# Two adaLN layers: layer 1's maxima in a ring of three, its operands handed on to the attention, and the modulation inside layer 0's projection

## The chip, the cores and the metric

The kernel runs on one core of a Trainium2 chip. The metric is the device time of one execution in microseconds. Five engines work side by side, each with its own instruction queue: PE (TensorE, matmuls out of SBUF into PSUM), DVE (VectorE), ACT (ScalarE), POOL (GpSimd) and SP (SyncE, which here issues the DMAs). They order themselves by semaphores only. The profile also gives the TensorE clock that was granted: 1.00 is 2.4 GHz, 0.50 is 1.2 GHz.

## The reference

Input x is 8 batches of 512 tokens of 256 features. Two layers follow one another. In each, a small vector per batch gives six modulation vectors (shift, scale and gate for the attention, the same for the feed-forward):

```python
mod = silu(c) @ wmod                      # (8, 6 * 256), for each of two layers
h = layernorm(x) * (1 + scale) + shift
x = x + gate * attention(h)               # gates are kept at least 0.25 from zero
h = layernorm(x) * (1 + scale2) + shift2
x = x + gate2 * feed_forward(h)
```

Layer 0's attention has 32 heads on 8 key heads and sees all keys. Layer 1's has 16 heads on 4 key heads, unit-length q and k after rotation, and a window of 32 keys back:

```python
scores = einsum('bhqd,bhkd->bhqk', q, k)
scores = where((row >= col) & (row - col < 32), scores, -1e30)
out = einsum('bhqk,bhkd->bqhd', softmax(scores), v) @ Wo.T
```

The feed-forwards (a gated one with a Hadamard transform in layer 0, a mixture of experts in layer 1) are not touched by the change.

## The kernel before, in words

The kernel is a sequence of phases; between two of them all engines meet at a barrier (`end_phase`). x stays in SBUF, features on the partitions, two tiles of 128 (DT = 2) by 4096 tokens. A batch is S = 512 tokens or QT = 4 query tiles of P = 128. q, k, v, the maxima ("shift") and the attention's output go from phase to phase through DRAM.

**Modulation** (lines 132 to 199). SP loads the condition, both layers' weights (1.5 MB each), two constant matrices and all of x (4 MB). PE multiplies 96 times (line 173), VectorE copies the product and applies 1 + scale and the bound of the gates in 13 linked instructions. SP waits for all of x before the phase ends.

**Projection** (`phase_project`, line 287, once per layer). Per batch: mean by PE (line 224), centring by VectorE (231), square by ScalarE (237), variance by PE (243), standard deviation, its inverse, and its spread over rows by PE (261), scaling by VectorE (267), then the shift and scale of the modulation by ScalarE (272). Then the q projection (422), the k and v projection (430), rotation on VectorE, and a split of each float32 value into three bf16 parts by ScalarE and GpSimd, which SP stores. Batches overlap: a list `one(b, u)` on each engine names the order of its steps. Layer 0's also clears operand rows on GpSimd for its attention.

**Maxima of layer 1** (`phase_max`, line 794). For each batch and each of L.G = 4 groups of L.R = 4 heads there are QT = 4 score tiles, 16 a batch. A tile is eight matmuls on PE into one of two PSUM buffers (RING = 2): for each head the mask (line 861) and q times k (862), 160 keys wide, or 128 for the first query tile. VectorE reduces each tile to its maxima (897). After a batch PE turns the maxima so that heads lie on the partitions (889), VectorE negates them and splits them into three bf16 parts (910 to 920), and only then goes on to the next batch. SP stores the parts, and then loads the operands of the batch after next (`load_operands`, 12 DMAs of q and k parts). Before its first load SP waits until GpSimd has cleared the operands' spare rows (789).

**Attention of layer 1** (`phase_attend1`, line 1279). It has operand buffers of its own, clears them again, and loads everything anew. Per group PE makes the scores of the keys of a query's own tile (1328, 1331) and of the tile before it (1335, 1338), three rows of each operand subtracting the maximum; ScalarE takes the exponential (1391, 1394); PE multiplies by v (1350, 1354); VectorE copies the result out of PSUM (1404); SP stores it. PE makes a group's scores ahead of the values of the group before. On SP's queue (`attend_transfers`) stand, in this order for each batch: the 13 loads of the batch after next, once the scores of the batch that holds their buffers are done; then for each group the store of its output, the load of v for the group after next, a wait for the store's landing.

Of the kernel before, what the change touches and what calls it, by code (L numbers as in the profile page):

```python
# [131 lines left out]
def phase_modulation(k, ins):  # L132
    nc = k.nc
    with ExitStack() as phase:
        sb, ps = alloc(nc, phase)
        cond = sb("mod_cond", [P, 2, DT, B])
        cond_silu = sb("mod_cond_silu", [P, 2, DT, B])
        wmod = sb("mod_wmod", [P, 2, DT, 6 * D])
        sign = sb("mod_sign", [P, 2, DT, B])
        mag = sb("mod_mag", [P, 2, DT, B])  # L140
        ps_mod = ps("mod_ps", [P, 2, 6 * DT, B])
        s_cond, s_wmod, s_const = k.sem("mod_cond_in"), k.sem("mod_wmod_in"), k.sem("mod_const_in")
        s_x, s_silu, s_mm = k.sem("x_in"), k.sem("mod_silu"), k.sem("mod_product")
        s_dve = k.sem("mod_dve")
        with nc.Block() as block:
            @block.sync
            def _(sp):
                sp.dma_start(cond[:, :, :, :], ins["condT"]).then_inc(s_cond, 16)
                for l in range(2):
                    sp.dma_start(wmod[:, l, :, :], ins["wmod"][:, l, :, :]).then_inc(s_wmod, 16)  # L150
                sp.dma_start(k.ident[:, :], ins["ident"]).then_inc(s_const, 16)
                sp.dma_start(k.mean_of[:, :], ins["mean_of"]).then_inc(s_const, 16)
                sp.dma_start(k.x[:, :, :], ins["xT"]).then_inc(s_x, 16)
                sp.wait_ge(s_const, 32)
                sp.wait_ge(s_x, 16)

            @block.gpsimd
            def _(pool):
                pool.memset(k.eps[:, :], LN_EPS)

            @block.scalar
            def _(act):
                act.wait_ge(s_cond, 16)
                act.activation(cond_silu[:, :, :, :], cond[:, :, :, :], ACT.Silu).then_inc(s_silu, 1)

            @block.tensor
            def _(pe):
                pe.wait_ge(s_silu, 1)
                pe.wait_ge(s_wmod, 32)
                for l in range(2):  # L170
                    for m in range(6 * DT):
                        for c in range(DT):
                            mm = pe.matmul(ps_mod[:, l, m, :], wmod[:, l, c, m * P:(m + 1) * P],
                                           cond_silu[:, l, c, :], start=(c == 0), stop=(c == DT - 1))
                mm.then_inc(s_mm, 1)

            @block.vector
            def _(dve):
                n = [0]

                def link(ins_):

                    n[0] += 1
                    ins_.then_inc(s_dve, 1)
                    dve.wait_ge(s_dve, n[0])

                dve.wait_ge(s_mm, 1)
                link(dve.tensor_copy(k.mod[:, :, :, :], ps_mod[:, :, :, :]))
                for chunk in (CA, CB):
                    v = k.mod[:, :, chunk * DT:(chunk + 1) * DT, :]  # L190
                    link(dve.tensor_scalar(v, v, 1.0, None, ALU.add))
                for chunk in (GA, GB):
                    v = k.mod[:, :, chunk * DT:(chunk + 1) * DT, :]
                    link(dve.tensor_scalar(mag[:, :, :, :], v, -1.0, 0.25, ALU.mult, ALU.max))
                    link(dve.tensor_tensor(mag[:, :, :, :], mag[:, :, :, :], v, ALU.max))
                    link(dve.tensor_scalar(sign[:, :, :, :], v, 0.0, 2.0, ALU.is_ge, ALU.mult))
                    link(dve.tensor_scalar(sign[:, :, :, :], sign[:, :, :, :], -1.0, None, ALU.add))
                    link(dve.tensor_tensor(v, sign[:, :, :, :], mag[:, :, :, :], ALU.mult))


# [86 lines left out]
def phase_project(k, L, ins, qs, ks, vs, ops=None):  # L287
# [8 lines left out]
    with ExitStack() as phase:  # L296
# [37 lines left out]
        norm = Norm(k, pre + "ln", sb, ps, L.n, SA, CA, RING)  # L334

# [19 lines left out]
        with nc.Block() as block:  # L355
            @block.sync
            def _(sp):
                for dst, name in ((wq, "wq"), (wkv, "wkv")):
                    sp.dma_start(dst[:, :, :], ins[f"{name}{L.n}"]).then_inc(s_w, 16)
# [43 lines left out]
                if ops:  # L403
                    sp.dma_start(ops.identb[:, :], ins["identb"]).then_inc(s_ops, 16)
                    sp.wait_ge(s_ops, 16)
# [4 lines left out]
                for u in range(2):  # L410
                    sp.wait_ge(s_out[u][0], 16 * QSTORES * (B // 2) + 16)
                    sp.wait_ge(s_out[u][1], 16 * KSTORES * (B // 2) + 16)
                    sp.wait_ge(s_vout[u], 16 * (B // 2) + 16)

            @block.tensor
            def _(pe):
                def product_q(b, u, t):
# [44 lines left out]
                def one(b, u, _):  # L462
# [11 lines left out]
                    if exists(b + 2):  # L474
                        norm.pe_mean(pe, b + 2, u)
# [11 lines left out]
                norm.pe_mean(pe, 0, 0)  # L487
                norm.pe_mean(pe, 1, 1)
                norm.pe_var(pe, 0, 0)
                norm.pe_spread(pe, 0, 0)  # L490
                pe.wait_ge(s_w, 32)
                if unit:
                    pe.wait_ge(s_tables, 16 * TABLES)
                rounds(pe, one)

            @block.vector
            def _(dve):
# [73 lines left out]
                norm.dve_centre(dve, 1, 1)  # L571
                norm.dve_invert(dve, 0)
                norm.dve_scale(dve, 0, 0)
                dve.wait_ge(s_tables, 16 * TABLES)
                rounds(dve, one)

            @block.scalar
            def _(act):
# [112 lines left out]

                norm.act_square(act, 0, 0)
                norm.act_std(act, 0, 0)
                norm.act_shift(act, 0, lambda c: h[:, 0, c, :], 0)
# [14 lines left out]
            def _(pool):  # L709
                for u in range(2):  # L710
                    pool.memset(vpad[u][:, :, :, :], 0.0).then_inc(s_ones, 1)
# [58 lines left out]


def load_operands(L, sp, qs, ks, qx, kx, b, sem):

    step, rows = len(L.pairs), len(L.pairs) * L.HD
    for r, (qp, kp) in enumerate(L.pairs):
        sp.dma_start(qx[r:rows:step, :, :].rearrange("d h n -> d (h n)"),
                     qs[ds(b, 1), qp, :, :, :].rearrange("o d h n -> (o d) (h n)")).then_inc(sem, 16)
        sp.dma_start(kx[r:rows:step, :, :].rearrange("d g n -> d (g n)"),
                     ks[ds(b, 1), kp, :, :, :].rearrange("o d g n -> (o d) (g n)")).then_inc(sem, 16)


def clear_spare_rows(L, pool, qx, kx, sem):

    n = 0
    if len(L.pairs) * L.HD < SHIFT:
        pool.memset(qx[64:SHIFT, :, :], 0.0).then_inc(sem, 1)
        pool.memset(kx[64:SHIFT, :, :], 0.0).then_inc(sem, 1)
        n = 2
    pool.memset(kx[SHIFT:ROWS, :, :], 1.0).then_inc(sem, 1)
    return n + 1  # L790

def phase_max(k, L, ins, qs, ks, shift):

    nc, windowed = k.nc, L.n == 1
    pre = f"max{L.n}_"
    with ExitStack() as phase:
        sb, ps = alloc(nc, phase)
        qx = [sb(pre + f"qx{u}", [P, L.H, S], BF16) for u in range(2)]  # L800
        kx = [sb(pre + f"kx{u}", [P, L.G, S], BF16) for u in range(2)]
        top = sb(pre + "top", [P, QT, L.H])
        neg, rest = sb(pre + "neg", [L.H, S]), sb(pre + "rest", [L.H, S])
        parts = sb(pre + "parts", [L.H, PARTS, S], BF16)
        RING = 2


        ps_s = [ps(pre + f"ps{n}", [P, L.R, SPAN] if windowed else [P, 2, S]) for n in range(RING)]
        ps_t = ps(pre + "ps_t", [L.H, QT, P])
        s_in = [k.sem(pre + f"in{u}") for u in range(2)]  # L810
        s_clear, s_mask = k.sem(pre + "clear"), k.sem(pre + "mask_in")
        s_score, s_top, s_turned = k.sem(pre + "score"), k.sem(pre + "top"), k.sem(pre + "turned")
        s_neg, s_chain, s_parts, s_out, s_pfree = (k.sem(pre + n) for n in ("neg", "chain", "parts", "out", "pfree"))
        GROUP = QT if windowed else L.R * QT // 2
        PER = L.G * GROUP
        DMAS = 2 * len(L.pairs)
        CHAIN = 3
        if windowed:
            mask = sb(pre + "mask", [P, WIN + P], BF16)
            identb = sb(pre + "identb", [P, P], BF16)  # L820

        with nc.Block() as block:
            @block.gpsimd
            def _(pool):
                for u in range(2):
# [98 lines left out]
def attend_transfers(L, sp, dram, qx, kx, v, o, s_in, s_v, s_oout, s_o, s_ofree, s_score, steps):  # L924
# [14 lines left out]
    def group(n, w, half, more):  # L939
# [4 lines left out]
        if more:  # L944
            load_v(n + 2, w)
# [1638 lines left out]
```

## Time and profile before

| | us |
|---|---|
| Three runs: median (lowest to highest) | 2846.69 (2841.16 to 2848.28) |
| Profiled execution: time | 2836.09 |
| Profiled execution: span, first to last instruction | 2834.3 |
| PE busy in the span | 2339.2 (83%) |
| DVE, ACT, POOL busy | 1518.1, 1271.7, 823.8 |
| Mean granted TensorE clock | 0.91 |

The span is what the profile sees of the profiled execution, 1.8 us less than its time. Busy shares are means over stages of different kinds, so what a change in one stage is worth is read from that stage's own rows: the stretch it takes, what each engine does in it, and what ended the wait of the engine that was late.

### The profile page before, as it was taken

The numbers are of one execution on the slowest core, as the hardware profiler recorded it, in microseconds if no ns is written. First come the engines' busy times: TensorE is split into PE (matmuls) and PEld (weight loads), VectorE is DVE, ScalarE is ACT, GpSimd is POOL, SyncE is SP. The second block draws the span as 40 slices with busy tenths as digits, with TensorE's granted clock in tenths as the row PEclk, the third lists the DMA queues.
The fourth block names the chain that finished last, engine by engine and source line by source line (L and its number), as shares of the span: only waits on it lengthen the run. The fifth ranks groups of instructions, "written<-read, shape, count | busy, mean of one in ns | idle before, by whom it ended". The sixth has DMA issues, their size and how long they took to land. (4 is left out here: it accounts for less than half of the span.)

```text
span 2834.3 us, 50656 instructions
## 1 busy us (share of the span) xinstructions
PE 2339.2 (83%) x16592; PEld 1567.0 (55%) x16592; DVE 1518.1 (54%) x1881; ACT 1271.7 (45%) x2261; POOL 823.8 (29%) x1037
## 2 busy tenths in 40 slices
PE   7858888888887599998957576696998799999961
PEld 5412222222223377776645365565775799999961
DVE  2858888888883433324647511242432455565534
ACT  1538888888883234333510054212453343343410
POOL 1810101010010222223720000002650566565656
PEclk8969999999999799999978787785999899999985
DMA  3731111111113100001243344340120222222114
GB/s 127 219 97 59 59 58 59 58 59 57 63 54 94 46 1 0 0 1 39 88 121 99 90 131 141 124 171 33 41 78 29 76 81 74 77 98 88 46 56 148
DMA packets 148471, 215.44 MB, mean 76 GB/s; under 512 B 25416, under 2 KB 106344, under 8 KB 143720
## 3 DMA queue, kind: packets, MB, share of 16 engines
q1 hardware_dynamic: 142208, 197.00, 22.1%
q0 software_dynamic: 6144, 16.79, 1.9%
q8 instruction: 82, 1.34, 0.2%
q14 instruction: 37, 0.30, 0.0%
HBM read 123.40 MB, written 89.52 MB: 75 GB/s over the span
## 5 line engine op out<-in xcount | busy, mean ns | idle before, releaser
L1275 DVE TENSOR_REDUCE att_top<-att_ps_m 128x2 f32<-128x1024 f32 x512 | 603.1, 1221 | 114.1 <-PE att_ps_m L1114 114.1
L1249 ACT ACTIVATE att_prob<-att_ps_s 128x512 f32<-128x512 f32 x1024 | 528.8, 602 | 106.9 <-PE att_ps_s L1130 106.8
L1130 PE MATMUL att_ps_s<-att_qx,att_kx 51*128 51x512 bf16 x1024 | 293.6, 382 | 79.5 <-ACT att_prob L1249 79.5
L2283 POOL TENSOR_TENSOR exp_hid_low<-exp_hid,exp_hid_high 128x256 fp32r<-128x256 f32 x320 | 242.6, 778 | 205.5 <-DVE exp_hid_high L2320 205.5
L1141 PE MATMUL att_ps_o<-att_prob,att_v 128*32 128x512 f32 x2048 | 273.6, 606 | 0.1
L2320 DVE CAST exp_hid_high<-exp_hid 128x256 fp32r<-128x256 f32 x320 | 193.2, 621 | 91.5 <-ACT exp_hid L2253 90.4
L1114 PE MATMUL att_ps_m<-att_kx,att_qx 48*128 48x512 bf16 x1024 | 201.3, 390 | 27.3 <-DMA att_v<-v_rows 20.2
L1130 PEld LDWEIGHTS att_ps_s<-att_qx,att_kx 51*128 51x128 bf16 x1024 | 78.7, 94 | 244.9 <-ACT att_prob L1249 210.9
L1046 POOL TENSOR_TENSOR att_neg<-att_zero,att_top 128x16 f32<-128x16 f32 x64 | 14.2, 222 | 627.2 <-DVE att_top L1275 627.2
L2253 ACT ACTIVATE exp_hid<-exp_ps_h,exp_b 128x256 f32<-128x256 f32 x320 | 152.2, 476 | 70.3 <-PE exp_ps_h L128 70.1
L126 PE MATMUL exp_ps_h<-exp_x_low,exp_w_high 128*128 128x256 f32 x640 | 182.2, 285 | 0.0
L127 PE MATMUL exp_ps_h<-exp_x_high,exp_w_low 128*128 128x256 f32 x640 | 182.1, 284 | 0.0
L128 PE MATMUL exp_ps_h<-exp_x_high,exp_w_high 128*128 128x256 f32 x640 | 181.9, 284 | 0.0
L127 PE MATMUL exp_ps_y<-exp_w_high,exp_hid_low 128*128 128x256 f32 x640 | 180.8, 283 | 0.0
L128 PE MATMUL exp_ps_y<-exp_w_high,exp_hid_high 128*128 128x256 f32 x640 | 180.7, 282 | 0.0
L126 PE MATMUL exp_ps_y<-exp_w_low,exp_hid_high 128*128 128x256 f32 x640 | 180.6, 282 | 0.0
L1114 PEld LDWEIGHTS att_ps_m<-att_kx,att_qx 48*128 48x128 bf16 x1024 | 50.0, 94 | 216.4 <-issue 154.8
L1668 POOL TENSOR_TENSOR ffn_hid_low<-ffn_hid,ffn_hid_high 128x512 fp32r<-128x512 f32 x64 | 84.0, 1313 | 223.9 <-ACT ffn_hid_high L1637 223.9
L861 PE MATMUL max_ps<-max_mask,max_identb 128*128 128x160 bf16 (+1 forms) x512 | 103.6, 257 | 54.0 <-DMA max_kx<-k_parts 25.9
L1685 DVE TENSOR_TENSOR ffn_hid<-ffn_gate,ffn_ps_l 128x512 f32<-128x512 f32 x64 | 44.0, 688 | 172.0 <-ACT ffn_gate L1634 157.8
L1391 ACT ACT_TABLE_LOAD x16 | 20.5, 1283 | 246.0 <-DVEq L1398 178.9
L897 DVE TENSOR_REDUCE max_top<-max_ps 128x640 f32 (+1 forms) x128 | 100.3, 791 | 49.6 <-PE max_ps L862 45.1
(288 smaller groups left out, 5244.9 us busy)
## 6 DMA issues: line engine op xcount, KB each, us to landing
o_rows<-att_o SPq DMA_DIRECT2D x96, 256.0 KB, 2.1
exp_w<-in_exp_w SPq DMA_DIRECT2D x16, 1024.0 KB
att_qx<-q_parts SPq DMA_DIRECT2D x128, 96.0 KB
max_qx<-q_parts SPq DMA_DIRECT2D x48, 256.0 KB
att_qx<-q_parts SPq DMA_DIRECT2D x48, 256.0 KB
expert_rows<-row_zero SPq DMA_DIRECT2D x42, 256.0 KB, 3.0
exp_rows<-expert_rows SPq DMA_DIRECT2D x42, 256.0 KB
expert_out<-exp_y SPq DMA_DIRECT2D x40, 256.0 KB
```

Of the source, the lines that this page charges most:

```text
L126: pe.matmul(dst, lhs[0], rhs[1], start=start, stop=False)
L127: pe.matmul(dst, lhs[1], rhs[0], start=False, stop=False)
L128: return pe.matmul(dst, lhs[0], rhs[0], start=False, stop=stop)
L861: pe.matmul(dst, identb[:, :], mask[:, skip:WIN + P], start=True, stop=False)
L1114: mm = pe.matmul(ps_m[m % RING][:, h, :], qx[u][lo:lo + ROWS_K, j, q * P:(q + 1) * P], kx[u][lo:lo + ROWS_K, :], start=True, stop=True)
L1130: pe.matmul(ps_s[bank(kt, i)][:, :], kx[u][lo:lo + ROWS_S, kt * P:(kt + 1) * P], qx[u][lo:lo + ROWS_S, jj, :], start=True, stop=True).then ...
L1141: mm = pe.matmul(ps_o[VW * j:VW * (j + 1), :], v[u][:, kt, :], prob[:, kt % 2, j, :], start=(kt == 0), stop=(kt == QT - 1))
L1249: act.activation(prob[:, kt % 2, HEADS[h], :], ps_s[bank(kt, h)][:, :], ACT.Exp, scale=SCALE).then_inc(s_prob, 1)
L1275: dve.tensor_reduce(top[w][:, :, m:m + 1], ps_m[m % RING][:, :, :], AX.X, ALU.max).then_inc(s_top, 1)
L2253: act.activation(hid[f % KEEP][:, :], ps_h[f % KEEP][:, 0:BLOCK], ACT.Gelu, bias=b1[u][:, f:f + 1]).then_inc(s_hid, 1)
L2283: pool.tensor_tensor(hid2[v][1][:, f, :], hid[f % KEEP][:, :], hid2[v][0][:, f, :].bitcast(FP32), ALU.subtract).then_inc(s_hid_low, 1)
L2320: dve.tensor_copy(hid2[v][0][:, f, :], hid[f % KEEP][:, :]).then_inc(s_hid_high, 1)
```

## The change

It has three parts.

1. **Modulation.** The phase is gone; `Modulation` is a set of steps that layer 0's projection calls. SP loads, in this order: condition, constants, batch 0 of x, layer 0's modulation weights, batch 1 of x, projection weights and tables, the other six batches of x, layer 1's modulation weights. PE makes batch 0's mean, then layer 0's 48 products, then goes on with batch 0's variance; layer 1's 48 products come after all rounds, and so do the gates on VectorE.
2. **Maxima.** `phase_max1` has a ring of three PSUM buffers; the batch's turning borrows one of them after the fourth tile of the next batch. ScalarE negates and rounds, GpSimd subtracts, VectorE only reduces. SP's loads come before the store, and wait for no clearing. In the last batches SP also loads the attention's masks, v and shift.
3. **Attention.** Operands (`Operands1`) live through both phases. The attention takes the last two batches first, from the buffers they are in. v comes by batch, with q, k and shift in one load of 14 DMAs, which waits until the values of the batch that holds the buffers are done. The output has four buffers. ScalarE waits for values to be done (`s_pv`), not for their copy (`s_o`).

```diff
+class Modulation:
+    def pe_products(self, pe, l):
+        pe.wait_ge(self.s_silu, 1)
+        pe.wait_ge(self.s_wmod[l], 16)
+        for m in range(6 * DT):
+            for c in range(DT):
+                mm = pe.matmul(self.ps[l][:, m, :], self.wmod[:, l, c, m * P:(m + 1) * P],
+                               self.silu[:, l, c, :], start=(c == 0), stop=(c == DT - 1))
+        mm.then_inc(self.s_mm, 1)
...
+        dve.wait_ge(self.s_mm, l + 1)
+        link(dve.tensor_copy(self.k.mod[:, l, :, :], self.ps[l][:, :, :]))
+        for chunk in (CA, CB):
+            link(dve.tensor_scalar(rows(chunk), rows(chunk), 1.0, None, ALU.add))
+        dve.sem_inc(self.s_done, 1)
...
+                if first:
+                    mod.sp_cond(sp)
+                    sp.dma_start(k.mean_of[:, :], ins["mean_of"]).then_inc(s_const, 16)
+                    sp.dma_start(k.ident[:, :], ins["ident"]).then_inc(s_const, 16)
+                    load_x(0)
+                    mod.sp_weights(sp, 0)
+                    load_x(1)
                 for dst, name in ((wq, "wq"), (wkv, "wkv")):
...
+                if first:
+                    for b in range(2, B):
+                        load_x(b)
+                    mod.sp_weights(sp, 1)
...
+                mean(0, 0)
+                if first:
+                    mod.pe_products(pe, 0)
+                else:
+                    mean(1, 1)
                 norm.pe_var(pe, 0, 0)
                 norm.pe_spread(pe, 0, 0)
+                if first:
+                    mean(1, 1)
...
                 rounds(pe, one)
+                if first:
+                    mod.pe_products(pe, 1)
...
+                if first:
+                    norm.dve_invert(dve, 0)
+                    norm.dve_scale(dve, 0, 0)
+                    mod.dve_finish(dve, 0)
+                    norm.dve_centre(dve, 1, 1)
...
                 rounds(dve, one)
+                if first:
+                    mod.dve_gates(dve, 0)
+                    mod.dve_finish(dve, 1)
+                    mod.dve_gates(dve, 1)
...
                 norm.act_std(act, 0, 0)
+                if first:
+                    act.wait_ge(mod.s_done, 1)
                 norm.act_shift(act, 0, lambda c: h[:, 0, c, :], 0)
...
+def phase_max1(k, ops, ins, qs, ks, vs, shift):
...
+        RING = 3
+        TILES = L.G * QT
+        EARLY = 4
...
+                def split(b, u):
+                    pool.wait_ge(s_part1, b + 1)
+                    wait(pool, s_parts, b)
+                    pool.tensor_tensor(rest[:, :], neg[:, :], parts[u][:, 0, :], ALU.subtract).then_inc(s_rest, 1)
+                    pool.wait_ge(s_part2, b + 1)
+                    pool.tensor_tensor(parts[u][:, 2, :], rest[:, :], parts[u][:, 1, :], ALU.subtract).then_inc(s_parts, 1)
...
+                with sp.Fori(0, B // 2 - 1) as i:
+                    for u in range(2):
+                        b = 2 * i + u
+                        sp.wait_ge(s_score, TILES * b + TILES)
+                        ops.load(sp, qs, ks, b + 2, u, s_in[u])
+                        store(b, u)
+                for u in range(2):
+                    ops.load_v(sp, vs, LAST + u, u, s_next)
+                for u in range(2):
+                    store(LAST + u, u)
+                    sp.wait_ge(s_out[u], 16 * (B // 2))
+                    ops.load_shift(sp, shift, LAST + u, u, s_next)
+                sp.wait_ge(s_next, 16 * 6)
...
+                def tile(b, u, t):
+                    g, q = t // QT, t % QT
+                    banks = ps_s[(t if t < EARLY else t + 1) % RING]
+                    if t < 3:
+                        wait(pe, s_top, TILES * b if t else TILES * b - 1)
+                    elif t < EARLY:
+                        pe.wait_ge(s_top, TILES * b + t - 2)
+                    elif t < EARLY + 2:
+                        pe.wait_ge(s_top, TILES * b + t - 1)
+                    elif t == EARLY + 2:
+                        wait(pe, s_neg, b)
+                    else:
+                        pe.wait_ge(s_top, TILES * b + t - 2)
...
+                def batch_tiles(b, u, i, before):
+                    for t in range(TILES):
+                        if t == 0:
+                            pe.wait_ge(s_in[u], 16 * ops.LOADS * i + 16 * ops.LOADS)
+                        if t == EARLY and before:
+                            turn(b - 1, 1 - u, 2)
+                        tile(b, u, t)
...
+                    act.activation(neg[:, :], ps_s[EARLY % RING][0:L.H, 0:2, :].rearrange("h a n -> h (a n)"),
+                                   ACT.Identity, scale=-1.0).then_inc(s_neg, 1)
...
+                    act.copy(parts[u][:, 0, :], neg[:, :]).then_inc(s_part1, 1)
+                    act.wait_ge(s_rest, b + 1)
+                    act.copy(parts[u][:, 1, :], rest[:, :]).then_inc(s_part2, 1)
...
+def phase_attend1(k, ops, ins, qs, ks, vs, shift, oscr):
...
+                def load(b, u):
+                    ops.load_v(sp, vs, b, u, s_in[u])
+                    ops.load_shift(sp, shift, b, u, s_in[u])
+                    ops.load(sp, qs, ks, b, u, s_in[u])
...
+                def stores(p, b):
+
+                    for g in range(L.G):
+                        sp.wait_ge(s_o, L.G * p + g + 3)
+                        sp.dma_start(oscr[ds(L.G * b + g, 1), :, :].rearrange("o p n -> p (o n)"),
+                                     o[:, g, :]).then_inc(s_oout[g], 16)
...
+                stores(0, B - 2)
+                sp.wait_ge(s_pv, L.G + 2)
+                load(0, 0)
+                stores(1, B - 1)
+                with sp.Fori(1, B // 2 - 1) as i:
+                    for u in range(2):
+                        p = 2 * i + u
+                        sp.wait_ge(s_pv, L.G * p + 2)
+                        load(p - 1, 1 - u)
+                        stores(p, p - 2)
...
+                def run(p, u, follow):
                     for g in range(L.G):
                         if g + 1 < L.G:
...
+                            scores(L.G * p + g + 1, g + 1, u)
+                        elif follow:
+                            follow()
+                            scores(L.G * p + L.G, 0, 1 - u)
+                        values(L.G * p + g, g, u)
...
-                        act.wait_ge(s_o, n + 1)
+                        act.wait_ge(s_pv, n + 1)
...
-                        dve.wait_ge(s_pv, n + 1)
-                        dve.wait_ge(s_ofree, n + 1)
-                        dve.tensor_copy(o[:, w, :], ps_o[w][:, :]).then_inc(s_o, 1)
...
+                        dve.wait_ge(s_pv, n + 3)
+                        dve.wait_ge(s_oout[g], 16 * p + 16)
+                        dve.tensor_copy(o[:, g, :], ps_o[g % 2][:, :]).then_inc(s_o, 1)
```

## Rows read from the trace of the kernel before

**Rows 1.** The page's first line.
```profile
span 2834.3 us, 50656 instructions
```

**Rows 2.** Stretches: length, busy us of PE, PEld, DVE, ACT, POOL, granted clock, DMA.
```profile
1454.50:1612.00 157.50, 114.93 (x1056) 84.74 (x1056) 123.28 (x168) 0.00 (x0) 0.00 (x0) 0.85 0.32 87
1612.00:1629.00 17.00, 0.00 (x0) 0.03 (x1) 0.00 (x0) 1.28 (x1) 3.55 (x2) 0.50 0.70 175
1629.00:1803.30 174.30, 129.06 (x2848) 103.92 (x2848) 21.48 (x32) 93.99 (x111) 0.00 (x0) 0.81 0.47 135
```

**Rows 3.** Timeline of the start: start, duration, engine, line, operation, count, idle before.
```profile
11.38 20.62 PE L173 MATMUL mod_ps<-mod_cond_silu,mod_wmod 128*128 128x8 f32 x96 [11.38 <-DMA mod_wmod<-in_wmod]
...
42.24 1.88 PE L243 MATMUL prj_ln_ps<-mean_of,prj_ln_squared 128*128 128x1 f32 x16
...
49.53 3.75 PE L422 MATMUL prj_ps_q<-prj_h,prj_wq 128*128 128x512 f32 x4 [2.96 <-ACT prj_h L272]
```

**Rows 4.** VectorE's timeline in the maxima.
```profile
1490.48 0.68 DVE L910 TENSOR_SCALAR max_neg<-max_ps_t 16x512 f32<-16x512 f32 x1 [0.77 <-PE max_ps_t L889]
...
1493.56 1.42 DVE L897 TENSOR_REDUCE max_top<-max_ps 128x512 f32 x2
...
1509.97 0.68 DVE L910 TENSOR_SCALAR max_neg<-max_ps_t 16x512 f32<-16x512 f32 x1 [0.77 <-PE max_ps_t L889]
```

**Rows 5.** Busy time in one group of the attention, from copy to copy.
```profile
1643.45:1646.98 3.53, 3.53 (x90) 2.91 (x89) 0.69 (x1) 2.73 (x3) 0.00 (x0) 1.00 0.29 98
```

**Rows 6.** SP's queue in the attention: issues of DMAs.
```profile
1623.89 0.46 SPq L932 DMA_DIRECT2D att_qx<-shift  x1
...
1674.83 0.56 SPq L776 DMA_DIRECT2D att_qx<-q_parts  x1
...
1682.89 0.29 SPq L932 DMA_DIRECT2D att_qx<-shift  x1
...
1699.32 0.57 SPq L776 DMA_DIRECT2D att_qx<-q_parts  x1
```

**Rows 7.** Timeline of the end of layer 0's projection: PE and SP.
```profile
143.53 1.12 PE L437 MATMUL prj_ps_v<-ident,prj_vT 128*128 128x128 f32 x4 [8.35 <-ACT prj_vT L616]
...
154.44 3.48 SPq L393 DMA_DIRECT2D k_parts<-prj_parts_k  x3
```

**Rows 8.** Timeline of the start of the maxima.
```profile
1438.75 3.54 POOL L789 MEMSET max_kx<- 3x2048 bf16 x2 [4.00 <-POOLq L97]
...
1450.26 0.59 SPq L778 DMA_DIRECT2D max_kx<-k_parts  x1
...
1454.47 0.28 PE L861 MATMUL max_ps<-max_mask,max_identb 128*128 128x128 bf16 x1 [25.85 <-DMA max_kx<-k_parts]
```

**Rows 9.** PE's timeline over two score tiles that did not wait.
```profile
1481.68 0.23 PE L861 MATMUL max_ps<-max_mask,max_identb 128*128 128x128 bf16 x1 [0.41 <-DVE max_top L897]
...
1482.25 0.23 PE L862 MATMUL max_ps<-max_kx,max_qx 96*128 x1
1482.37 0.24 PE L861 MATMUL max_ps<-max_mask,max_identb 128*128 128x160 bf16 x1
```

**Rows 10.** Durations by tile (min/median/max ns): small steps, additions, reductions.
```profile
L587 ACT CAST prj_parts_k<-prj_rot_k x16: 601/612/614, 70.2 to 1429.5; 64x512 bf16<-64x512 f32 x16
L726 POOL TENSOR_TENSOR prj_rest_k<-prj_rot_k,prj_parts_k x16: 1144/1148/1158, 70.8 to 1431.7; 64x512 f32<-64x512 f32 x16
L353 DVE TENSOR_TENSOR prj_rot_k<-prj_rot_k,prj_rot_sin_k x8: 1562/2039/4811, 67.5 to 137.3; 64x512 f32<-64x512 f32 x8
...
L1275 DVE TENSOR_REDUCE att_top<-att_ps_m x512: 1214/1218/1227, 165.5 to 858.1; 128x2 f32<-128x1024 f32 x171
```

**Rows 11.** SP's queue at the end of the maxima.
```profile
1609.50 0.33 SPq L832 DMA_DIRECT2D shift<-max_parts  x1
```

**Rows 12.** Busy time by microsecond about a wait of the attention.
```profile
1683.00:1684.00 1.00, 0.00 (x0) 0.00 (x0) 0.00 (x0) 0.00 (x0) 0.00 (x0) 0.65 1.21 266
...
1693.00:1694.00 1.00, 1.00 (x16) 0.68 (x14) 0.00 (x0) 0.71 (x2) 0.00 (x0) 0.73 0.25 62
```

More of the change, by code:

```diff
@@ L128, in halves_product @@
     return pe.matmul(dst, lhs[0], rhs[0], start=False, stop=stop)
[L132 to L198, printed above, removed]
@@ L334, in phase_project @@
         norm = Norm(k, pre + "ln", sb, ps, L.n, SA, CA, RING)
+        first = L.n == 0
+        if first:
+            mod = Modulation(k, ins, sb, ps)
+            s_xin, s_const, s_eps = [k.sem(f"x_in{n}") for n in range(3)], k.sem("const_in"), k.sem("eps")
         def exists(b):
@@ L413, in _, with mean @@
                     sp.wait_ge(s_vout[u], 16 * (B // 2) + 16)
+                if ops:
+                    sp.wait_ge(s_ops, 16)
             @block.tensor
             def _(pe):
+                def mean(b, u):
+                    if first and isinstance(b, int) and b <= 2:
+                        pe.wait_ge(s_xin[b], 16 * (B - 2) if b == 2 else 16)
+                    norm.pe_mean(pe, b, u)
                 def product_q(b, u, t):
@@ L709, in _ @@
             def _(pool):
+                if first:
+                    pool.memset(k.eps[:, :], LN_EPS).then_inc(s_eps, 1)
                 for u in range(2):
@@ L1275, in _, with __init__, load, load_v @@
                             dve.tensor_reduce(top[w][:, :, m:m + 1], ps_m[m % RING][:, :, :], AX.X, ALU.max).then_inc(s_top, 1)
-def phase_attend1(k, ins, qs, ks, vs, shift, oscr):
+class Operands1:
+    def __init__(self, k, sb):
+        self.qx = [sb(f"att1_qx{u}", [P, L1.H, S], BF16) for u in range(2)]
+        self.kx = [sb(f"att1_kx{u}", [P, L1.G, S], BF16) for u in range(2)]
+        self.v = [sb(f"att1_v{u}", [P, L1.G, QT * VW]) for u in range(2)]
+        self.mask_q, self.mask_own = sb("att1_mask_q", [P, WIN + P], BF16), sb("att1_mask_own", [P, S], BF16)
+        self.mask_prev = sb("att1_mask_prev", [P, L1.R * (QT - 1) * WIN], BF16)
+        self.identb = sb("att1_identb", [P, P], BF16)
+    LOADS = 2 * len(L1.pairs)
+    def load(self, sp, qs, ks, b, u, sem):
+        step, rows = len(L1.pairs), len(L1.pairs) * L1.HD
+        for r, (qp, kp) in enumerate(L1.pairs):
+            sp.dma_start(self.qx[u][r:rows:step, :, :].rearrange("d h n -> d (h n)"),
+                         qs[ds(b, 1), qp, :, :, :].rearrange("o d h n -> (o d) (h n)")).then_inc(sem, 16)
+            sp.dma_start(self.kx[u][r:rows:step, :, :].rearrange("d g n -> d (g n)"),
+                         ks[ds(b, 1), kp, :, :, :].rearrange("o d g n -> (o d) (g n)")).then_inc(sem, 16)
+    def load_v(self, sp, vs, b, u, sem):
+        sp.dma_start(self.v[u][:, :, :], vs[ds(L1.G * b, L1.G), :, :].rearrange("g p n -> p g n")).then_inc(sem, 16)
+    def load_shift(self, sp, shift, b, u, sem):
+        sp.dma_start(self.qx[u][SHIFT:ROWS, :, :],
+                     shift[ds(b, 1), :, :, :].rearrange("o q h n -> (o q) h n")).then_inc(sem, 16)
@@ L1299, in phase_attend1 @@
         s_in = [k.sem(f"att1_in{u}") for u in range(2)]
-        s_v = [k.sem(f"att1_v_in{u}") for u in range(2)]
-        s_oout = [k.sem(f"att1_o_out{u}") for u in range(2)]
-        s_clear, s_score, s_prob, s_mask = (k.sem("att1_" + n) for n in ("clear", "score", "prob", "mask_in"))
-        s_pv, s_o, s_ofree = (k.sem("att1_" + n) for n in ("pv", "o", "o_free"))
-        DMAS = 2 * len(L.pairs) + 1
+        s_oout = [k.sem(f"att1_o_out{g}") for g in range(L.G)]
+        s_score, s_prob, s_pv, s_o = (k.sem("att1_" + n) for n in ("score", "prob", "pv", "o"))
@@ L1334, in scores @@
                     pe.wait_ge(s_prob, STEPS * n + 3)
-                    pe.matmul(ps_prev[:, :, :], identb[:, :], mask_prev[:, :], start=True, stop=False)
+                    pe.matmul(ps_prev[:, :, :], identb[:, :], ops.mask_prev[:, :], start=True, stop=False)
                     for q in range(NP):
```

404 lines of the change are left out of this document (181 added, 223 removed).

## The prediction

> **What bounds the kernel now.** The profiled execution has a span of 2834.3 us [rows 1] and a time of 2836.1 us; the median of the three runs shown is 2846.7 us, 10.6 us above it. I make the sum against 2836.1 us and move it at the end. I read the stages first, as busy time by stretch: besides the start the change touches only the maxima of layer 1 (1454.5 to 1612) and its attention (1612 to 1803.3). No engine is the bound there. VectorE is busy 123 of 157.5 us in the maxima, PE 129 of 174.3 us in the attention, and for 17 us ahead of it nobody computes [rows 2]. So I then asked the timelines what ends the idle stretches.
>
> At the start, PE multiplies by the modulation weights from 11.38 to 32.0 us, and the first q projection starts at 49.53 us [rows 3]. In the maxima a batch takes some 19.5 us (1490.48 to 1509.97): 16 reductions, then five VectorE instructions that split the maxima, up to 1493.56, during which no bank comes free for PE [rows 4]. In the attention a group of four heads takes 3.53 us while its operands are there, with PE busy all of it [rows 5]. A batch of four such groups takes 24.5 us, though (1674.83 to 1699.32), not 14.1. The rest is PE waiting for values: their transfer stands on SP's queue behind 13 loads of the next batch, issued from 1674.83 to 1683.2 [rows 6].
>
> **The start.** What goes is the modulation as a stage of its own. Ahead of the first product there stand now 2.2 MB (constants, one batch of x, one layer's weights); before, PE waited until 11.38 us for both layers' weights, 3 MB [rows 3]. That puts the products between 8.5 us (in proportion to the bytes) and 15.1 us (data no earlier, and four matmuls of the first mean ahead of them, 3.75 us like those of the q projection). I take 10.5. Half of the 96 products, at 20.62/96 = 0.215 us each, take 10.3 us: 20.8. From the first variance matmul to the first q projection it was 49.53 - 42.24 = 7.3 us [rows 3]; I add 1.5 us for VectorE's three modulation steps, which now stand between scaling and shift, and for variance at the lower clock: 29.6. That would gain 19.9; I take **19.5**, with 15 and 25 as ends. Batch 1's centring waits behind those VectorE steps too, but its square follows batch 0's shift on ScalarE in both kernels.
>
> Moved to the end: layer 1's 48 products, 10.3 us after PE's last transposes (143.53 + 1.12), to 155.0 in the old time, and some 3 us of small VectorE steps: 158. SP issues its last stores until 154.44 + 3.48 = 157.9 and must see them land [rows 7]. I cost this at nothing; the stores are its cover, and without them it would be 3 us. The late x batches and weights (4.6 MB) stand on SP behind the tables and long ahead of the first q store: no cost.
>
> **Maxima.** SP no longer waits for GpSimd's 3.5 us of clearing before it loads. Gain **3.5**. PE still starts 3.6 us after the first batch's last load was issued (1450.26 + 0.59 to 1454.47) [rows 8].
>
> Per batch: with a ring of three the slower of PE and VectorE sets the pace. PE's unhindered tiles start 0.69 us apart [rows 9]; two ready tiles take VectorE 1.42 us, 0.71 each [rows 4]. Sixteen are 11.4 us; PE's four turning matmuls, now inside the next batch, and the bank lent to them add some 0.8: 12.2. Loads have a batch's time: 12 issues at 0.67 us [rows 6] and 2 to 3.6 us of landing, 10 to 11.6: they just fit. The first batch starts at the lower clock: 14.0. The splitting goes to ScalarE and GpSimd beside the next batch's tiles; it holds only tile 6's bank, which its first step frees. At 0.61 us for a ScalarE and 1.15 for a GpSimd step [rows 10] the chain is 0.7 + 3 x 0.61 + 2 x 1.15 + handovers = 5.4 us, and only the last batch's is open. The section: 14.0 + 7 x 12.2 + 5.4 = 104.8 us, against 1609.5 - 1454.5 = 155.0 [rows 8, 11]. Gain **50.2**; ends 35 (14.3 a batch) and 56 (11.4).
>
> **Handover.** From the last store at 1609.50 to the first score at 1629.0 it was 19.5 us: operands were loaded anew [rows 2, 11]. Now masks, values and the last two batches' operands are there. The store's landing and the meeting of the engines take 2.5, as before (1609.50 to 1612), one load of the shift some 3: 5.5. Gain **14.0**, 12 to 15.
>
> **Attention.** Two batches run from what is loaded: the first takes about 18 us (lower clock, filling), the second like those after it. The last takes 14.1. For six of them a wait ends last: the next batch's operands are loaded into buffers that the batch before frees with its last values. SP first issues that batch's last store (copy 0.69 us [rows 5] and issue, 1.0), then 14 loads at 0.67 us (12 took 1674.83 to 1682.89 [rows 6]): 10.7 us. Landing takes 3 to 3.6 more. PE wants the data after three groups, 10.6 us. So it waits 3.0 to 3.7 and then has the batch's last group before it, 3.53: 17.2 to 17.9, plus what the clock costs. In this trace it had fallen to its lower level by 1684, with PE idle, and was back at the upper by 1694 [rows 12]; a shorter wait may escape that or not: 0 to 2.5 us. I take 18.0; ends 16.2 (landing 2 us, no fall) and 20.4. That ScalarE waits no longer for VectorE's copy gives nothing, as PE is the pace. VectorE's new wait is for a store a batch old. The section: 18 + 6 x 18.0 + 14.1 = 140.1 us against 174.3. Gain **34.2**; 20 to 45.
>
> The bytes of one such load, 2.5 MB with the store, are near what the queue moves: 266 GB/s at a busy share of 1.21 [rows 12], so 9.4 us, just inside the issue time. The Trainium skill, DMA: Bandwidth & Descriptors, section Specifications, gives some 27 GiB/s for each engine. By that figure sixteen of them would move those bytes in an estimated 5.7 us, and the attention would gain the 45 of the upper end; the row, with less at a share over 1, doesn't bear this out.
>
> **Sum.** 19.5 + 3.5 + 50.2 + 14.0 + 34.2 = 121.4; 2836.1 - 121.4 = 2714.7 us, or 2725.3 from the median. I take 2720.
>
> **Rivals.**
> (a) Loads land later than I think. At the attention's start the shift's issue ended at 1624.35 and PE began at 1629.0, 4.65 us later [rows 2, 6]. With 4.65, and 2.8 for the clock each time, a batch takes 10.7 + 4.65 + 3.53 + 2.8 = 21.7: 22 us back, 2742. For it: the queue is nearly full. Against: there a second batch's loads followed behind, here stores.
> (b) The good ends together: 16.2 us a batch and 25 us at the start: 2704.
> (c) GpSimd's subtractions hold VectorE up. In the first projection an addition of two SBUF operands on VectorE took 1.56 to 4.81 us, its length changing from batch to batch, beside a busy GpSimd. Two subtractions of 1.15 us in each of eight batches: 18 us back, 2738. Against: all 512 reductions out of PSUM in layer 0 took 1.214 to 1.227 us, though GpSimd worked beside some [rows 10]. The Trainium skill, SBUF — State Buffer, section Who interferes with whom, has the port that the two share held for a whole instruction, with tensor_reduce exempt; the trace agrees with the exemption.
> (d) The move at the start brings little, because x and weights land as late as before: 14 us back, 2734.
> (e) Slower: PE stays at its lower clock through both sections because waits keep cutting its work. Tiles then take 2 x 0.57 us (1481.68 to 1482.25 [rows 9]), 18.2 a batch and 151 in all; groups take 7.06, 234 in all. That gains 4 and loses 60, with 37 gained elsewhere: 2855. It decides once the granted clock of the attention is under about 0.55; it was 0.81 with longer waits [rows 2].
>
> **How the numbers follow.** Forecast 0.57, (a) 0.18, (b) 0.15, (c) 0.03, (d) 0.05, (e) 0.02. The range, 2692 to 2748, takes in (a) to (d) from either baseline. About 0.3% (8.5 us) is what a measurement can tell from no change. Only (e) is slower, and something between (d) and (e) would be the same: faster 0.97, same 0.01, slower 0.02.
>
> **What would show it.** First q projection near 30 us, and layer 1's products done before SP's last store lands. In the maxima 12.2 us a batch, hardly a wait of VectorE, no split on it. First score some 5.5 us after the last shift store. In the attention no wait for values but one of some 3 us a batch for the batch's operands, and batches of 18 us. Wrong would be: waits for loads inside the maxima, reductions stretched beside GpSimd, or a granted clock in the attention below 0.8.

## The result, and the profile after

Median 2730.7 us (2718.3 to 2735.3, four runs) against 2844.2 us for the kernel before on the same chip: a ratio of 0.9593, 95% interval 0.9557 to 0.9629. The forecast was 2720. The profiled execution took 2733.1 us, with a span of 2731.3 us against 2834.3 [rows 1].

The stages first. Busy time by stretch of the changed kernel (the columns are those of [rows 2]): the maxima, the handover, the attention.

```profile
1430.80:1532.50 101.70, 88.02 (x1056) 72.80 (x1056) 92.49 (x128) 14.57 (x24) 18.31 (x16) 0.97 0.55 143
1532.50:1538.40 5.90, 0.00 (x1) 0.03 (x2) 0.00 (x0) 0.00 (x0) 0.01 (x1) 0.50 0.08 17
1538.40:1692.60 154.20, 128.72 (x2848) 102.96 (x2848) 22.13 (x32) 95.56 (x112) 0.00 (x0) 0.86 0.53 142
```

Laid beside [rows 2], VectorE's 123 us have become 92, nearly the length of the maxima. In the attention PE has the same 129 us of work but now in 154, not 174, with a granted clock of 0.86 instead of 0.81.

| part (from its first to its last mark) | before, us | after, us | gain | forecast |
|---|---|---|---|---|
| start, to the first score of layer 0's attention | 164.9 | 140.7 | 24.2 | 19.5 |
| from SP's last store of layer 1's projection to the first tile of the maxima | 19.7 | 17.0 | 2.7 | 3.5 |
| maxima, to the last store of shifts | 155.0 | 101.75 | 53.3 | 50.2 |
| handover, to the first score | 19.5 | 5.9 | 13.6 | 14.0 |
| attention, to the last copy | 174.3 | 153.5 | 20.8 | 34.2 |
| all that the change does not touch | | | -11.6 | 0 |

The touched parts gained 114.6 us, near the 113.6 between the medians. The two traces differ by 103.0, because untouched stages took 11.6 us longer in this execution. Of these, 6.6 us lie between the second out-projection and the experts, where six traces of this study took 390 to 404 us for the same instructions, with granted clocks of 0.88 down to 0.84: chance. The other 5.0 I take for chance as well, which isn't shown.

Timeline of the changed kernel, PE, VectorE and SP, from the start to the end of layer 0's projection ([rows 3] and [rows 7] before).

```profile
6.40 3.43 PE L219 MATMUL prj_ln_ps<-x,mean_of 128*128 128x512 f32 x4 [6.40 <-DMA x<-in_xT]
11.11 8.85 PE L162 MATMUL mod_ps<-mod_cond_silu,mod_wmod 128*128 128x8 f32 x48 [1.28 <-DMA mod_wmod<-in_wmod]
19.81 3.55 PE L238 MATMUL prj_ln_ps<-mean_of,prj_ln_squared 128*128 128x1 f32 x16
...
30.95 1.95 PE L441 MATMUL prj_ps_q<-prj_h,prj_wq 128*128 128x512 f32 x4 [0.58 <-ACT prj_h L267]
...
118.61 1.12 PE L456 MATMUL prj_ps_v<-ident,prj_vT 128*128 128x128 f32 x4 [8.35 <-ACT prj_vT L654]
119.51 10.25 PE L162 MATMUL mod_ps<-mod_cond_silu,mod_wmod 128*128 128x8 f32 x48
...
129.52 3.46 SPq L406 DMA_DIRECT2D k_parts<-prj_parts_k  x3
...
132.59 0.17 DVE L194 TENSOR_TENSOR mod<-mod_sign,mod_mag 128x16 f32<-128x16 f32 x1
...
140.72 1.04 PE L960 MATMUL att_ps_m<-att_kx,att_qx 48*128 48x512 bf16 x4 [10.96 <-DMA att_v<-v_rows]
```

The first q projection starts at 30.95, not 49.53 us, and its four matmuls take 1.95 instead of 3.75 us: it starts at the upper clock. VectorE's last step on layer 1's modulation ends at 132.76, SP's last issue at 132.98.

Timeline of the changed kernel, SP and PE, in the maxima and the attention: two stores of shifts a batch apart, the last one, and then one round of the attention ([rows 6] and [rows 11] before).

```profile
1487.08 0.33 SPq L1203 DMA_DIRECT2D shift<-max_parts  x1
...
1498.98 0.34 SPq L1203 DMA_DIRECT2D shift<-max_parts  x1
...
1532.54 0.34 SPq L1203 DMA_DIRECT2D shift<-max_parts  x1
...
1538.40 0.58 PE L1375 MATMUL att_ps_own<-att_mask_own,att_identb 128*128 128x512 bf16 x1 [10.24 <-ACTq L1431]
...
1570.63 0.61 PE L1375 MATMUL att_ps_own<-att_mask_own,att_identb 128*128 128x512 bf16 x1 [3.51 <-DMA att_kx<-k_parts]
...
1574.79 1.08 PE L1397 MATMUL att_ps_o<-att_own,att_v 128*32 128x128 f32 x16
...
1578.19 0.41 SPq L1149 DMA_DIRECT2D att_v<-v_rows  x1
...
1587.50 1.18 SPq L1145 DMA_DIRECT2D att_kx<-k_parts  x1
...
1591.10 0.61 PE L1375 MATMUL att_ps_own<-att_mask_own,att_identb 128*128 128x512 bf16 x1 [3.85 <-DMA att_kx<-k_parts]
```

A batch of maxima takes 11.9 us here (11.8 in the mean of six). This round of the attention takes 20.5 us: scores 4.16 (to 1574.79), values, copy and store 3.4 (to 1578.19), the load's issue 10.5 (to 1588.68), landing 2.4, which is counted from the last issue's end to PE's start. Issue and landing differ from load to load, 8.9 to 10.5 and 2.4 to 5.0 us, and a short issue goes with a late landing: together they take 12.7 to 13.3 us in the first five of the six loads and 14.3 in the last. SP and PE, two rounds later:

```profile
1619.68 0.41 SPq L1149 DMA_DIRECT2D att_v<-v_rows  x1
...
1628.04 0.54 SPq L1145 DMA_DIRECT2D att_kx<-k_parts  x1
...
1632.37 0.60 PE L1375 MATMUL att_ps_own<-att_mask_own,att_identb 128*128 128x512 bf16 x1 [3.81 <-DMA att_kx<-k_parts]
```

PE's waits in the attention, by what ended them:

```profile
PE att_ps_own L1375 <- DMA att_kx<-k_parts: 24.6, 6, 5.2
```

Six waits, 4.1 us in the mean, all for operands and none for values.

### The profile page after: what moved, and what is told of

Its sections match the earlier page's. It is cut to its first block and busy times, and to the rows that moved or that the text cites. A ratio compares the mean times of both kernels' runs of the same rounds, so it can differ in the third digit from the quotient of the medians.

```text
span 2731.3 us, 49387 instructions
## 1 busy us (share of the span) xinstructions
PE 2319.8 (85%) x16592; PEld 1562.6 (57%) x16592; DVE 1490.8 (55%) x1854; ACT 1286.1 (47%) x2285; POOL 838.1 (31%) x1051
## 3 DMA queue, kind: packets, MB, share of 16 engines
q1 hardware_dynamic: 142944, 193.04, 22.7%
## 5 line engine op out<-in xcount | busy, mean ns | idle before, releaser
L2294 ACT ACTIVATE exp_adapter<-exp_ps_a 128x256 f32<-128x256 f32 x40 | 15.3, 383 | 246.1 <-DVE exp_y L2377 215.6
L128 PEld LDWEIGHTS exp_ps_h<-exp_x_high,exp_w_high 128*128 128x128 f32 x640 | 125.3, 196 | 0.0
L126 PEld LDWEIGHTS exp_ps_h<-exp_x_low,exp_w_high 128*128 128x128 f32 x640 | 125.0, 195 | 0.0
```

What stands on the lines that cost most here:

```text
L126: pe.matmul(dst, lhs[0], rhs[1], start=start, stop=False)
L128: return pe.matmul(dst, lhs[0], rhs[0], start=False, stop=stop)
```

## The experiments

Each edit is shown in short; its semaphores and loops are left out.

**Loads triggered earlier** (early_loads). q, k and shift are free to be overwritten once the last scores of a batch are done; only v must wait for the last values.

```diff
-    sp.wait_ge(s_pv, L.G * p + 2); load(p - 1, 1 - u)    # v, shift, q, k
-    stores(p, p - 2)                                     # four groups
+    store(p, b, 0); store(p, b, 1)
+    sp.wait_ge(s_score, STEPS * L.G * p + STEPS * L.G)
+    ops.load_shift(sp, shift, p, u, s_in[u]); ops.load(sp, qs, ks, p, u, s_in[u])
+    store(p, b, 2); store(p, b, 3)
+    sp.wait_ge(s_pv, L.G * p + L.G + 2); ops.load_v(sp, vs, p, u, s_vin[u])
```

> Base: the changed kernel. In its attention SP waits for a batch's last values before it loads q, k, shift and v of the batch two places on. Here q, k and shift are loaded once the batch's last scores are done, and only v waits for its last values. Theory (PE's wait in each batch comes from when the load is triggered, not from how long it takes): the load, 10.5 us of issue and 2.4 of landing in the changed kernel, now has a group of values and four groups, 15.8 us, so PE's six waits of 3.5 to 5.2 us go, with the lower clock behind each: batches of 14.1 instead of 20.8 us, attention 113 instead of 153 us, time about 2691. Rival (the queue is the bound: 2.5 MB a batch need longer than 14 us): waits of 1 to 3 us stay, batches of 16 to 17 us, attention near 130, time about 2708.

Measured: 2695.4 us (ratio to before 0.9485, 0.9458 to 0.9512), 35 us below the changed kernel. Busy time over its attention, and PE's waits there:

```profile
1537.00:1652.60 115.60, 109.49 (x2817) 94.03 (x2848) 22.13 (x32) 94.89 (x112) 0.00 (x0) 0.99 0.64 190
```
```profile
PE att_ps_own L1378 <- ACTq L1433: 10.7, 1, 10.7
PE att_ps_own L1378 <- issue: 4.6, 29, 0.2
```

No wait for operands is left (10.7 us is the handover), the clock is 0.99, and the attention takes 114.5 us. The theory holds: the wait came from the trigger. The queue carries a load of 2.3 MB and a batch's four stores, 1.0 MB, in each 14.1 us, so it is no bound at this pace.

**Half the bytes, as many issues** (half_bytes).

```diff
-    ops.load(sp, qs, ks, b, u, s_in[u])
+    ops.load(sp, qs, ks, b, u, s_in[u], 2)     # heads 0:H/2 and groups 0:G/2 of each part
```

> Base: the changed kernel. In the attention each of the twelve q and k transfers of a batch moves only the first half of its heads, so half of the scores use old operands; number and order of the issues are as before. Theory (the load takes as long as SP takes to issue it, some 0.63 us for each of 14 transfers, and then a landing): little changes, PE's wait shrinks by at most 1.5 us, batches stay at 19.3 to 20.8 us. Rival (the queue's bytes set it, 2.5 MB a batch with the stores; now 1.5): the load of 12.9 us from first issue to PE's start shrinks to about 10, batches near 17.5 us.

Measured: rounds of 20.40, 20.14, 17.42, 15.87 and 17.10 us, and an attention of 138.9 us instead of 153.5; neither number fits all rounds. PE's timeline has the reason. The rows are the first recorded scores after a wait, the wait in brackets; the mask's matmul ahead of each has no record in this trace, and 0.4 us of a bracket at the lower level, 0.2 at the upper, are its own:

```profile
1588.48 0.63 PE L1379 MATMUL att_ps_own<-att_qx,att_kx 99*128 99x128 bf16 x4 [3.83 <-DMA att_kx<-k_parts]
...
1608.62 0.63 PE L1379 MATMUL att_ps_own<-att_qx,att_kx 99*128 99x128 bf16 x4 [3.54 <-DMA att_kx<-k_parts]
...
1626.04 0.39 PE L1379 MATMUL att_ps_own<-att_qx,att_kx 99*128 99x128 bf16 x4 [1.90 <-DMA att_kx<-k_parts]
...
1641.91 0.39 PE L1379 MATMUL att_ps_own<-att_qx,att_kx 99*128 99x128 bf16 x4 [1.90 <-DMA att_kx<-k_parts]
```

Half the bytes do not shorten the issue: it takes 10.3 to 10.9 us in the first three loads, where SP was held up at two transfers, and 8.9 in the next two, where it was not. They do shorten the landing, to 1.6 to 1.9 us in these five loads, without the mask's matmul. So where SP was not held up a load takes 10.6 to 10.7 us from its first issue to PE's start; the changed kernel's takes 12.7 to 13.3 whether its issue took 8.9 or 10.5. Issue alone does not set its length, as the theory has it; the bytes count too, as the rival has it, and its "about 10" is nearest where nothing was held up.

The round of 20.40 us lost 4.5 us against that of 15.87: 2.0 by held-up transfers, and 2.6 ahead of the load's first issue. Those 2.6 are the clock, which neither expectation named. Behind the waits of 3.83 and 3.54 four matmuls take 0.63 us, the lower level, and that slow group also triggers the next load later; behind those of 1.90 they take 0.39. The median of 2701.1 us holds chance gains elsewhere, 13 us of them between the second out-projection and the experts, so this verdict rests on the rounds.

**PE kept busy through the wait** (keep_busy), to price the clock by itself.

```diff
+    for _ in range(14):
+        pe.matmul(ps_spare[:, :], identb[:, :], ops.mask_own[:, :], start=True, stop=True)
     pe.wait_ge(s_in[u], 16 * DMAS * rounds)
```

> Base: the changed kernel. In the attention, where PE waits for the next batch's operands, it first multiplies 14 times the identity by the mask into a spare bank, some 3.0 us at the upper clock, and then waits; nothing else is moved. Theory (of the 2.8 us by which a batch exceeds the forecast 18.0, some 2.3 are the lower clock behind each wait of 3.5 us or more, which makes the next scores take 4.16 instead of 1.9 us): the clock stays up, the load is triggered earlier for it, batches of 18.0 to 18.6 instead of 20.8 us, time about 2717. Rival (the excess is landing and queueing of the loads, and the clock only hides in it): batches stay at 20 us or more, time unchanged within 5 us.

Measured: 2714.5 us (0.9507, 0.9462 to 0.9551), 16 us below the changed kernel. PE's timeline over two rounds, and busy time over one:

```profile
1583.28 3.20 PE L1420 MATMUL att_ps_spare<-att_mask_own,att_identb 128*128 128x512 bf16 x14
1587.20 0.39 PE L1376 MATMUL att_ps_own<-att_mask_own,att_identb 128*128 128x512 bf16 x1 [0.72 <-DMA att_kx<-k_parts]
...
1601.33 3.20 PE L1420 MATMUL att_ps_spare<-att_mask_own,att_identb 128*128 128x512 bf16 x14
1605.58 0.39 PE L1376 MATMUL att_ps_own<-att_mask_own,att_identb 128*128 128x512 bf16 x1 [1.05 <-DMA att_kx<-k_parts]
```
```profile
1589.00:1608.00 19.00, 17.95 (x390) 13.46 (x391) 2.77 (x4) 12.47 (x16) 0.00 (x0) 1.00 0.66 178
```

PE still stands 3.9 to 4.4 us without a score, but the clock stays at 1.00: rounds of 18.05 to 18.38 us, 18.25 in the mean, and an attention of 139.8 us. From a round's start to the copy of the values behind its first scores it takes 3.67 us, against 5.9 to 6.1 in the changed kernel, which is 2.3 of the 2.5 us that a round gains; issue and landing together stay at 12.9 to 13.7 us. The theory holds: useless work buys back 2.5 us a round, 13.7 in the section.

**The old start** (old_start): the kernel before, with layer 1's maxima and attention from the changed one.

```diff
+        phase_modulation(k, ins)
+        k.end_phase()
-                mod = Modulation(k, ins, sb, ps)     # and its calls in phase_project
```

> The kernel before with layer 1's maxima and attention of the changed kernel, so the modulation is a stage of its own again. Against the changed kernel, theory (18.6 us until the first q projection, and 6.3 more because the projection then starts at the lower clock): 24 us slower, about 2755, with the stretch from the first q projection to the last transposes of layer 0 at 94 us instead of 87.7. Rival (the 6.3 us were chance in one trace): 18 us slower, about 2749, that stretch at 88 us here too.

Measured: 2753.4 us (0.9685, 0.966 to 0.9709), 22.7 slower than the changed kernel by medians. Timeline of PE, and busy time from the first q projection to the last transposes:

```profile
48.70 3.75 PE L422 MATMUL prj_ps_q<-prj_h,prj_wq 128*128 128x512 f32 x4 [2.96 <-ACT prj_h L272]
...
54.32 1.96 PE L422 MATMUL prj_ps_q<-prj_h,prj_wq 128*128 128x512 f32 x4
```
```profile
48.70:138.70 90.00, 77.57 (x316) 44.57 (x316) 71.35 (x84) 48.71 (x72) 66.27 (x45) 0.96 0.61 179
```

The projection again starts at the lower clock, but for a shorter time than in the kernel before: 90.0 us where that took 94.0. All seven traces with the new start lie at 87.5 to 88.1. So the second gain was there in both traces of the old start, but of 2.3 and of 6.3 us; theory and rival are each half right.

**Subtractions on VectorE** (split_on_vector).

```diff
-    pool.tensor_tensor(rest[:, :], neg[:, :], parts[u][:, 0, :], ALU.subtract)
-    pool.tensor_tensor(parts[u][:, 2, :], rest[:, :], parts[u][:, 1, :], ALU.subtract)
+    if before and t in (9, 12):        # VectorE, between the next batch's reductions
+        split(b - 1, 1 - u, t // 12)
```

> Base: the changed kernel, with the two subtractions that split each batch's maxima put on VectorE (between tiles 8 and 9 and tiles 11 and 12 of the next batch) instead of GpSimd. Theory (VectorE sets the pace of the maxima): two instructions of about 0.6 us more for each of seven batches, 8 to 10 us, batches of 13.1 instead of 11.85 us; the last batch's open chain is 1 us shorter. Time about 2739. Rival (PE or the loads set the pace, VectorE has room): batches stay within 0.3 us of 11.85, time unchanged.

Measured: 2733.1 us. Its stores of shifts, and VectorE's groups over 60 us of the maxima:

```profile
1491.79 0.33 SPq L1190 DMA_DIRECT2D shift<-max_parts  x1
...
1504.82 0.34 SPq L1190 DMA_DIRECT2D shift<-max_parts  x1
```
```profile
L1280 DVE TENSOR_REDUCE max_top<-max_ps 128x4 f32<-128x640 f32 x75 | 54.8, 780 | 1.3
L1266 DVE TENSOR_TENSOR max_rest<-max_neg,max_parts 16x512 f32<-16x512 f32 x5 | 3.3, 670 | 0.0
L1269 DVE TENSOR_TENSOR max_parts<-max_rest,max_parts 16x512 bf16<-16x512 f32 x5 | 3.3, 670 | 0.0
```

Batches of 13.0 us: 1.2 more for 2 x 0.67, and a section of 110.0 instead of 101.75. VectorE is the pace. The median moved by 2.4 us only, since in these runs other stages were faster; the section, not the total, carries this verdict.

**Two banks instead of three** (ring_of_two).

```diff
-    pe.wait_ge(s_top, TILES * b + t - 2)
+    pe.wait_ge(s_top, TILES * b + t - 1)
```

> Base: the changed kernel. In the maxima PE waits before each tile for one reduction more, so that only two of the three banks are ever in use; the splitting stays on ScalarE and GpSimd. It parts the gain of the maxima (155.0 to 101.75 us) between the ring and the split. Theory (both count): before, 16 tiles took 19.5 - 3.1 = 16.4 us of a batch, 1.02 each; with two banks they take that again, batches of 16.4 us, section 8 x 16.4 + 7 = 138 us, time about 2767. Rival (the ring of two was only slow because the split stood in it; alone it keeps VectorE's pace, 0.74 a tile): batches of 11.9 to 12.3 us, section 102 to 105, time 2731 to 2734.

Measured: 2739.4 us (0.9631, 0.9591 to 0.967), batches of 13.3 us, a section of 112.9. Its stores, VectorE's group over 60 us and the clock of that stretch:

```profile
1503.22 0.34 SPq L1203 DMA_DIRECT2D shift<-max_parts  x1
...
1516.44 0.33 SPq L1203 DMA_DIRECT2D shift<-max_parts  x1
```
```profile
L1278 DVE TENSOR_REDUCE max_top<-max_ps 128x4 f32<-128x640 f32 x73 | 55.0, 788 | 5.8 <-PE max_ps L1241 3.4
```
```profile
1460.00:1520.00 60.00, 50.81 (x597) 39.52 (x598) 54.27 (x73) 7.90 (x13) 11.44 (x10) 1.00 0.60 160
```

Both expectations miss. The third bank is worth 1.5 us a batch, 11 of the 53 us; the other 42 were there with two banks, once the split had left VectorE. They are more than the split's own 3.1 us a batch, 24.8 in all. VectorE's waits over the whole section, two rows of the kernel before and one of this run, account for about the rest:

```profile
DVE max_top L897 <- PE max_ps L862: 45.1, 52, 26.4
DVE max_neg L910 <- PE max_ps_t L889: 6.2, 8, 0.8
```
```profile
DVE max_top L1278 <- PE max_ps L1241: 29.1, 26, 22.9
```

Without the first wait of each, the one for the section's start, the waits for scores fall from 18.7 to 6.2 us, and the 6.2 for the turning go. Some of the waits for scores were the clock's: in the kernel before PE stands for 2.05 us while VectorE splits, and runs at the lower level right after, where here the clock is 1.00 over 60 us.

```profile
1494.31 0.32 PE L861 MATMUL max_ps<-max_mask,max_identb 128*128 128x160 bf16 x1 [2.05 <-DVE max_top L897]
```
```profile
1493.50:1496.50 3.00, 2.19 (x16) 1.97 (x16) 2.22 (x3) 0.00 (x0) 0.00 (x0) 0.50 0.10 16
```

No run separates the clock from the rest: the rewritten phase also has its loop over groups unrolled, and turns a batch inside the next one. What three banks would bring beside the old split was not tried.

**Without layer 1's modulation** (no_second_products).

```diff
-    mod.pe_products(pe, 1)
-    mod.dve_finish(dve, 1); mod.dve_gates(dve, 1)
+    dve.memset(k.mod[:, 1, :, :], 0.25)
```

> Base: the changed kernel without layer 1's modulation: its 48 products behind the first projection and VectorE's steps on them are left out, and a constant stands in their place, so the output is another. The prediction had them hidden behind SP's last stores. Theory (hidden): from PE's last transposes of layer 0's projection to the first score of its attention it stays at 22.1 us, within 0.4. Rival (the products, which end 0.2 us ahead of SP's last issue in the changed kernel, have become what ends last): that stretch falls to the 21.4 us of the kernel before or below it.

Measured, on PE's timeline: 22.24 us from the last transposes to the first score, against 22.11.

```profile
116.22 1.11 PE L456 MATMUL prj_ps_v<-ident,prj_vT 128*128 128x128 f32 x4 [8.35 <-ACT prj_vT L651]
138.46 1.04 PE L957 MATMUL att_ps_m<-att_kx,att_qx 48*128 48x512 bf16 x4 [21.12 <-DMA att_v<-v_rows]
```

The products are hidden, though they end 0.2 us ahead of SP's last issue. With them or without, the stretch is 0.8 to 0.9 us longer than the 21.35 us of the kernel before; why stays open. The single time of 2710.7 us says nothing here.

## Why the prediction was right, and where not

**Start: 24.2 for 19.5.** The move itself gave 18.6: products at 11.11 (10.5 foreseen), q at 30.95 (29.6). That q came out so near has some luck in it: the products took 8.9 us, not 10.3, and from variance to q it took 11.1, not 8.8; and in the seven traces with the new start q begins at 28.5 to 32.2 us. What I missed is that the lower clock, which covered the first projection until about 60 us in the kernel before, now falls on the steps ahead of it. I had read the 3.75 us of [rows 3] without asking what clock it showed. Two more rows of the kernel before, the same four matmuls' worth of work at either level:

```profile
56.35 3.76 PE L422 MATMUL prj_ps_q<-prj_h,prj_wq 128*128 128x512 f32 x4
...
63.51 1.88 PE L430 MATMUL prj_ps_kv<-prj_h,prj_wkv 128*128 128x512 f32 x4
```

**Layer 1's products at the end: nothing, as forecast** (no_second_products).

**Maxima: 53.3 for 50.2.** VectorE's pace, no wait for loads and no stretched reduction, as forecast; 11.8 us a batch for 12.2. Rival (c) falls: reductions took 783 ns in the mean and 825 at most with GpSimd's subtractions in the section, 780 and 826 without them. The Trainium skill, SBUF — State Buffer, section Who interferes with whom, has tensor_reduce free of that contention; these numbers agree. The working gave the pace to the ring of three; 42 of the 53 us came with two banks already, once VectorE no longer split (ring_of_two).

**Handover: 13.6 for 14.0,** by the steps foreseen, though not in their sizes: the store's landing took 1.8 us, the shift's load and the meeting behind it 4.1, for 2.5 and 3.

**Attention: 20.8 for 34.2, the step that failed.** The wait, its place and its cause were as foreseen: six times, for the batch's operands, behind 14 issues. The 10.7 us of the working are 1.0 for copy and store and 14 x 0.67 = 9.4 for the issue, which make 10.4. Over the six loads copy and store took 1.1 to 1.8 us, the issue 9.5 in the mean, the landing 3.7 (3 to 3.6 foreseen). The mis-sized term is the clock: "0 to 2.5 us. I take 18.0" left it next to nothing, and it cost 2.5 each time; with the clock held (keep_busy) a round takes 18.25 us and the section 139.8, for 140.1 foreseen. That the section agrees so well is in part luck: its first batch took 14.6 us for 18, its last 15.5 for 14.1. The upper end of 20.4 fell short of the mean round of 20.8, and the sign that was to tell, a granted clock below 0.8 in the attention, did not come: 0.86 in the mean hid a slow group behind each wait. Rival (a) came near with 21.7: its 2.8 for the clock is about what was there, its landing of 4.65 was reached by one load of six. Nor are 266 GB/s what the queue can move at most: in the microsecond from 1580 on it moved 401. The Trainium skill, TensorE: Matmul & The Clock Gate, section HAM oscillation — how this bites in real kernels, describes a loop whose bursts of matmuls each end in a wait for a transfer, and which is put back to the lower clock in every round. The changed kernel's rounds agree, with a granted clock of 0.83 to 0.84. The section's remedy is to restructure the loop so that PE stays busy; early_loads does that in its own way, at 0.99.

**The total.** From the median before of 2844.2 the sum of gains, 121.4, would be 2722.8 us; it became 2730.7, 7.9 more. The parts miss 6.8 of that: 13.4 too much in the attention and 1.2 in the two handovers, less 7.8 too little in start and maxima. So the total lies near because two misses cancel in part, which is luck.

## What to carry to other kernels

Load each operand when its own last reader is done, not when the whole buffer set is: splitting one trigger into two gained 35 us, a third as much as the whole change. Price a wait of PE by its length and by the clock behind it: waits of 4.1 us in the mean made rounds of 20.8 us out of 14.1. Where VectorE has short steps between its long ones, moving them to idle engines can be worth more than their own time: here 42 us for 24.8, as waits around them went too (part of that may be the unrolled loop's).

## What the runs showed of the hardware

I had not expected how much hangs on a microsecond of waiting: with the same loads (half_bytes) the scores ran at the upper level after PE had stood for 1.7 us and at the lower after 2.6 to 3.4, and rounds took from 15.9 to 20.4 us. Nor that 14 matmuls without use in such a wait make the kernel 16 us faster. Nor that a load of 2.3 MB takes some 13 us from first issue to PE's start, in five loads of six, whether SP issues its 14 transfers in 8.9 or in 10.5 us. Most of them took SP 0.5 to 0.6 us to issue, but one or two in many rounds 1.0 to 2.0; what holds these up stays open.
